# Second cross-attention stage reordered by tile, first weights and inputs requested earlier, three loops changed

## What was changed

- Load and fold: four first inputs of the fold (`ctx`, `wkv`, `wqo`, `bout`) live in tensors made earlier and are requested by ScalarE's queue while the tokens load.
- First cross: the loop is written out. Normalisation goes from VectorE to ScalarE, and the division by the sum from VectorE to GpSimd.
- Second cross: its weights are requested in the bitnet stage. Each slot turns one tile, six slots ahead; normalisation goes from VectorE to ScalarE; the reciprocal of 512 columns is made in two halves; the keys' low parts are made on GpSimd; the order of the setup changes.
- MLP: the first layer's weights are requested before the second cross stage; the others inside the stage. Turns and projections alternate. The ring of residual tiles is 4 deep instead of 8, that of `xs` 12 instead of 16.
- Attention: the loop is written out; only the last columns of the stacks are zeroed, part of it by VectorE, which also builds the first item's queries.

```diff
@@ cross_stage
-                slots(pe, [(4, turn_p), (1, turn_x), (2, logits), (4, project)], TILES)
+                in_order([(4, turn_p), (1, turn_x), (2, logits), (4, project)])
...
+                def norm(n, k):                                   # scalar
+                    x_turned.room(act, n, 2)
+                    act.activation(xn[:, k], G["X"][:, bass.ds(n, 1), :].rearrange("p o d -> p (o d)"), ACT.Identity,
+                                   scale=G["RSTD"][:, bass.ds(n, 1)], bias=nb[:, bass.ds(n, 1)]).then_inc(xn_ready.sem, 1)
-                slots(act, [(4, high_p), (1, high_x), (3, exps), (2, logit)], TILES)
+                in_order([(0, norm), (4, high_p), (1, high_x), (3, exps), (2, logit)])
...
+                def divide(n, k):                                 # gpsimd
+                    inverse_ready.done(pool, n + 1)
+                    pool.tensor_tensor(heads(S[:, k]), heads(S[:, k]), wide(ri[:, k]), ALU.mult).then_inc(probs_ready.sem, 1)
-                slots(pool, [(0, shift)], TILES)
+                in_order([(1, divide), (0, shift)])
...
@@ second_cross_stage
-        if i == 0 and g + 1 < GROUPS:
-            uses += [("x", GT * (g + 1) + j) for j in range(GT)]
-        if i in (1, 2) and g + 1 < GROUPS:
-            uses.append(("q", KC * (g + 1) + i - 1))
+        if s + 6 < TILES:
+            uses.append(("x", s + 6))
+        if i >= 2 and g + 1 < GROUPS:
+            uses.append(("q", KC * (g + 1) + i - 2))
...
-                for dst, src in ((ctx[:], "ctxT"), (wk[:], "l1_wk"), (bk[:], "l1_bk")):
-                    sp.dma_start(dst, D[src]).then_inc(k_in, 16)
...
@@ bitnet_stage
+                for w in C:
+                    sp.dma_start(C[w][:], D[w if w in ("ctxT", "mask2") else "l1_" + w]).then_inc(coming_in, 16)
+                sp.wait_ge(coming_in, 16 * len(C))
...
@@ mlp_stage
-                    if valid(s):
-                        for n in tiles(s):
-                            turn(n)
-                    if valid(s - 2):
-                        for n in tiles(s - 2):
-                            project(n)
+                    for i in range(GT):
+                        if valid(s):
+                            turn(GT * s + i)
+                        if valid(s - 2):
+                            project(GT * (s - 2) + i)
...
@@ attention_stage
-        for t in range(2):
-            body(t, t, 0, t > 0, False)
-        with eng.Fori(0, (ITEMS - 4) // BUFS) as i:
-            for u in range(2, 2 + BUFS):
-                body(i * BUFS + u, u % BUFS, i + u // BUFS, True, True)
-        for t in range(ITEMS - 2, ITEMS + 2):
-            body(t, t % BUFS, t // BUFS, t <= ITEMS, True)
+        for t in range(ITEMS + 2):
+            body(t, t % BUFS, t // BUFS, 0 < t <= ITEMS, t > 1)
...
-                for m in (ks[:], qs[:], mask_a[:], zero[:]):
+                for m in (zero[:], ks[:, :, :, :, 3 * HD:], mask_a[:]):
                     pool.memset(m, 0.0).then_inc(zeroed, 1)
...
@@ request_first_fold (new; called in the load stage)
+    act.dma_start(F["ctx"][:], D["ctxT"]).then_inc(F["ctx_in"], 16)
+    act.dma_start(F["wkv"][:], D[L + "_wk"][:, :, 0:RP * P]).then_inc(F["wkv_in"], 16)
+    act.dma_start(F["wqo"][:], D[L + "_wqT"][:, 0:RP, :]).then_inc(F["wqo_in"], 16)
+    act.dma_start(F["bout"][:], D[L + "_bout"]).then_inc(F["bout_in"], 16)
```

More of the change, by code:

```diff
@@ L251, in _ @@
             def _(sp):
[L252 to L258, removed]
+                for r in range(1, 4):
                     at = (r % 2) * RP
-                    if r:
-                        sp.wait_ge(proj, RP * r)
+                    sp.wait_ge(proj, RP * r)
                     sp.dma_start(wkv[:], D[L + ("_wk", "_wv")[r // 2]][:, :, at * P:(at + RP) * P]).then_inc(wkv_in, 16)
-                    if r:
-                        sp.wait_ge(fold, ends[r - 1])
+                    sp.wait_ge(fold, ends[r - 1])
                     sp.dma_start(wqo[:], D[L + ("_wqT", "_wout")[r // 2]][:, at:at + RP, :]).then_inc(wqo_in, 16)
@@ L386, in cross_stage @@
 def cross_stage(nc, G, D, L, F):
-    second = L == "l1"
-    scale = 0.25 if second else 0.125
+    scale = 0.125
     with stage(nc, "cross_" + L) as (sb, ps, sem):
@@ L444, in logits @@
                             m = mm3(pe, sc[k][h][:], xh[:, k, c, :], xl[:, k, c, :], ah, al,
-                                    c == 0, c == KC - 1 and not second)
-                        if second:
-                            m = pe.matmul(sc[k][h][:], ones[:], F["ROW"][:, bass.ds(b, 1), cols, :], start=False, stop=True)
+                                    c == 0, c == KC - 1)
                         m.then_inc(logits_made.sem, 1)
@@ L587, in _ @@
-                slots(v, [(4, low_p), (1, low_x), (3, normalise), (2, maximum), (0, norm), (4, finish)], TILES)
-                out_used.done(v, 2 * TILES if second else TILES)
+                    out_made.done(v, n + 1)
+                    v.scalar_tensor_tensor(x, po[:], G["GATE"][:, 0:1], x, ALU.mult, ALU.add).then_inc(out_ready.sem, 1)
+                    out_ready.done(v, n + 1)
+                    v.bn_stats(G["STAT"][:, bass.ds(n, 1), :].rearrange("p o s -> p (o s)"), x).then_inc(out_used.sem, 1)
@@ L590, in _ @@
+                in_order([(4, low_p), (1, low_x), (3, total), (2, maximum), (4, finish)])
+                out_used.done(v, TILES)
             @block.sync
             def _(sp):
[L592 to L604, removed]
@@ L607, in second_cross_stage, with second_cross_tensors, sb @@
-def second_cross_stage(nc, G, D):
+                sp.dma_start(maski[:], D["mask1"]).then_inc(mask_in, 16)
+def second_cross_tensors(nc, mem):
+    def sb(what, shape, dt=F32):
+        return mem.enter_context(nc.sbuf_tensor(f"l1_{what}", shape, dt))
+    W = {w: sb(w, [P, KC, DIM]) for w in ("wk", "wv", "wq")}
+    W.update({"ctxT": sb("ctx", [P, KC, BATCH * KEYS]), "bk": sb("bk", [P, KC]), "bq": sb("bq", [P, KC]), "mask2": sb("mask", [P, BATCH * KEYS], I32)})
+    return W
+def second_cross_stage(nc, G, D, W):
@@ L765, in _ @@
                     m.then_inc(k_made, 1)
-                pe.wait_ge(v_in, 32)
+                pe.wait_ge(wql_ready, 1)
+                for m8 in range(KC):
+                    queries(m8)
                 pe.wait_ge(ctx2_ready, 2)
@@ L858, in _ @@
                         copy_p(s - 2)
-                    if g + 1 < GROUPS:
-                        if i == 0:
-                            for j in range(GT):
-                                high_x(GT * (g + 1) + j)
-                        if i in (1, 2):
-                            high_q(KC * (g + 1) + i - 1)
+                    if i >= 2 and g + 1 < GROUPS:
+                        high_q(KC * (g + 1) + i - 2)
+                    if s + 7 < TILES:
+                        normalise(s + 7)
             @block.gpsimd
@@ L935, in copy_p, with inverse @@
                     v.tensor_copy(pt[:, g % 2, 4:8, i * P:(i + 1) * P], tp[1][:].rearrange("p (q t) -> p q t", q=4)).then_inc(p_copied_dve, 1)
-                def divide(u):
-                    g, m8 = divmod(u, KC)
+                def inverse(u, half):
+                    cols = slice(half * GC // 2, (half + 1) * GC // 2)
                     v.wait_ge(weighted, u + 1)
@@ L941, in divide @@
                         v.wait_ge(attended, u)
[L942 to L943 removed]
+                    v.reciprocal(inv[:, cols], asum[:, cols]).then_inc(inverse_halves, 1)
+                def divide(u):
+                    g, m8 = divmod(u, KC)
+                    v.wait_ge(inverse_halves, 2 * u + 2)
                     if g >= 2:
@@ L955, in finish @@
                     v.bn_stats(G["STAT"][:, n, :], out[:, n % OUT]).then_inc(stats_done, 1)
-                for n in range(GT):
-                    normalise(n)
-                v.wait_ge(k_in, 48)
+                v.scalar_tensor_tensor(nb[:], G["MEAN"][:], -1.0, G["RSTD"][:], ALU.mult, ALU.mult).then_inc(nb_ready, 1)
+                v.tensor_scalar(mk.rearrange("p b k -> p (b k)"), maski[:], 0.0, None, ALU.not_equal).then_inc(mk_ready, 1)
+                v.wait_ge(wqh_ready, 1)
+                v.tensor_tensor(wql[:], wq[:], wqh[:].bitcast(F32), ALU.subtract).then_inc(wql_ready, 1)
+                for i in range(GT):
+                    low_x(i)
+                v.wait_ge(mk_ready, 1)
+                for m8 in range(KC):
+                    v.wait_ge(k_made, m8 + 1)
+                    v.scalar_tensor_tensor(km[:, m8], tp[m8][:, 0:CK], bk[:, m8:m8 + 1], mk.rearrange("p b k -> p (b k)"),
+                                           ALU.add, ALU.mult).then_inc(km_ready, 1)
                 for c in range(KC):
@@ L980, in _ @@
                         v.tensor_tensor(vp[rows, b, :, HD * e:HD * (e + 1)], half((av, asum)[b % 2][rows, 0:DIM], e),
-                                        half(bv[rows, :], e), ALU.add).then_inc(vp_ready, 1)
-                v.wait_ge(wqh_ready, 1)
```

(75 more changed lines are left out.)

320 lines of the change are left out of this document (152 added, 168 removed).

## The computation

```python
# x: (4, 1024, 256), ctx: (4, 64, 256), 16 heads
x = x + tanh(g_xattn[0]) * cross0(layernorm(x), ctx)     # heads of 64, softmax over 64 keys, @ Wout + bout
x = x + tanh(g_ffn[0])   * bitnet(layernorm(x))          # quantised linear, depthwise conv, silu, linear
x = x + tanh(g_xattn[1]) * cross1(layernorm(x), ctx)     # below
x = x + tanh(g_ffn[1])   * block(layernorm(x))           # RMS norm, causal self attention, 4-expert MoE

def cross1(x, y):                                         # heads of 16
    Q, K, V = heads(x @ Wq + bq), heads(y @ Wk + bk), heads(y @ Wv + bv)
    p = softmax(where(mask == 0, -1e9, Q @ K.T / 4))      # 16 heads x 64 keys = 1024 columns
    x1 = layernorm(x + (p @ V) @ Wo + bo) * g1 + be1
    return layernorm(x1 + relu(x1 @ W1 + b1) @ W2 + b2) * g2 + be2
```

## The kernel as it stood

| what | value |
|---|---|
| median of 3 executions | 2715.91 us (2704.46 to 2717.08) |
| the profiled execution, its own time | 2713.19 us |
| its span | 2711.5 us |
| busy, share of the span | TensorE 79%, VectorE 68%, ScalarE 42%, GpSimd 20% |
| first cross, 203 to 271 us | TensorE busy 66.78 of 68.00, VectorE 62.61, GpSimd 20.40, granted clock 1.00 |
| second cross, 746 to 813 us | TensorE busy 55.80 of 67.00, VectorE 50.83, granted clock 0.90 |
| MLP, 1017 to 1085 us | TensorE busy 61.33 of 68.00, VectorE 46.38, granted clock 0.92 |
| attention, 1559 to 1627 us | TensorE busy 67.64 of 68.00, VectorE 56.32, granted clock 1.00 |
| tokens `X<-in_x` | four requests of 1024 KB, 9.7 us from issue to landing (median) |

### Its profile

One profiled execution on the slowest core, in us unless ns is written; L12 is line 12 of the kernel. 1 busy time (PEld: TensorE's weight loads), 2 busy tenths in 40 slices (PEclk: granted clock), 3 DMA queues, 4 the chain that ended last, 5 costly groups with the idle time before them and its releaser, 6 DMA issues. The chain is left out here.

```text
span 2711.5 us, 43094 instructions
## 1 busy us (share of the span) xinstructions
PE 2151.7 (79%) x13674; PEld 1602.3 (59%) x13674; DVE 1836.3 (68%) x3151; ACT 1143.0 (42%) x2260; POOL 534.8 (20%) x645
## 2 busy tenths in 40 slices
PE   4799925554788579956479999999783999999997
PEld 2588814333555368845345555555362888888886
DVE  5699879986677666659668787787174454554543
ACT  2455426441544244415317676677483222222221
POOL 3423200000333133323433333331110000000000
PEclk9999968776888889979869999999695999999998
DMA  3000000000000210003411111110143000000001
GB/s 122 8 0 0 0 31 0 1 0 26 1 20 18 74 43 13 1 16 132 139 34 42 42 42 41 41 41 17 31 157 133 9 17 17 16 17 16 17 1 63
DMA packets 105507, 97.71 MB, mean 36 GB/s; under 512 B 8416, under 2 KB 92128, under 8 KB 104800
## 3 DMA queue, kind: packets, MB, share of 16 engines
q1 hardware_dynamic: 104016, 92.41, 10.9%
q10 hardware_dynamic: 1296, 2.76, 0.3%
HBM read 57.00 MB, written 38.01 MB: 35 GB/s over the span
## 5 line engine op out<-in xcount | busy, mean ns | idle before, releaser
L2254 DVE TENSOR_REDUCE attention_negmax<-attention_psum_a 128x2 f32<-128x1024 f32 (+3 forms) x384 | 354.8, 952 | 79.3 <-PE attention_psum_a L2168 52.4
L2290 ACT ACTIVATE attention_weights<-attention_psum_b 128x512 f32<-128x512 f32 (+3 forms) x768 | 321.8, 498 | 131.3 <-PE attention_psum_b L2194 129.7
L2759 ACT ACTIVATE moe_hf<-moe_psum_hidden 128x512 f32<-128x512 f32 x176 | 104.5, 599 | 315.0 <-PE moe_psum_hidden L114 304.2
L2194 PE MATMUL attention_psum_b<-attention_qT,attention_kT 64*128 64x512 f32 (+3 forms) x768 | 213.2, 421 | 3.9 <-ACT attention_weights L2290 2.5
L2162 PE MATMUL attention_psum_a<-attention_kT,attention_qT 64*128 64x512 f32 (+3 forms) x768 | 176.2, 407 | 18.1 <-DVE attention_negmax L2254 7.3
L2194 PEld LDWEIGHTS attention_psum_b<-attention_qT,attention_kT 64*128 64x128 f32 x768 | 104.9, 190 | 120.2 <-ACT attention_weights L2290 85.7
L2208 PE MATMUL attention_psum_pv<-attention_weights,attention_v_in 128*32 128x512 f32 (+3 forms) x1536 | 167.7, 517 | 1.0 <-POOL attention_weights L2112 0.9
L2112 POOL TENSOR_SCALAR_AFFINE_SELECT attention_weights<-attention_weights 128x512 f32<-128x512 f32 x128 | 81.2, 634 | 397.4 <-ACT attention_weights L2290 397.4
L2796 DVE CAST moe_A_high<-moe_hf 128x512 fp32r<-128x512 f32 x128 | 54.5, 426 | 129.1 <-ACT moe_hf L2759 128.8
L2162 PEld LDWEIGHTS attention_psum_a<-attention_kT,attention_qT 64*128 64x128 f32 x768 | 88.7, 191 | 65.3 <-issue 17.7
L2778 DVE SCALAR_TENSOR_TENSOR X<-moe_psum_out,WT,X 128x192 f32 x128 | 53.3, 416 | 85.1 <-PE moe_psum_out L114 85.1
(11 more groups left out here) (444 smaller groups left out, 6651.3 us busy)
## 6 DMA issues: line engine op xcount, KB each, us to landing
qkv<-qkv_out SPq DMA_DIRECT2D x32, 512.0 KB, 2.9
attention_qk_in<-qkv SPq DMA_DIRECT2D x16, 512.0 KB, 4.2
attention_v_in<-qkv SPq DMA_DIRECT2D x16, 512.0 KB, 4.1
xf_turned<-after_xs SPq DMA_DIRECT2D x32, 256.0 KB, 2.0
moe_xs<-xf_turned SPq DMA_DIRECT2D x8, 1024.0 KB, 6.2
X<-in_x SPq DMA_DIRECT2D x4, 1024.0 KB, 9.7
residual<-cross_l_out SPq DMA_DIRECT2D x32, 128.0 KB, 1.7
mlp_r<-residual SPq DMA_DIRECT2D x32, 128.0 KB, 2.0
```

What stands on the lines that cost most here:

```text
L2194: pe.matmul(bank[:, 0:cols.stop - cols.start], kT[q, k, h // 2, j * P:(j + 1) * P], qT[q, k, h // 2, cols], start=True, stop=True).then_in ...
L2254: v.tensor_reduce(nm[:, f, i, 2 * p:2 * p + 2], ring_a[x % 2][:, :, 0:n_cols], AX.X, ALU.max, negate=True)\
L2290: act.activation(pt[:, x % PT, h, lo:HALF], ring_b[(k + y) % 3][:, 0:HALF - lo], ACT.Exp).then_inc(b_read.sem, 1)
L2759: act.activation(hf[:, j % 2], hid[u % RING][:], ACT.Gelu).then_inc(act_read.sem, 1)
```

## On the chip

New time over old: 0.9663, so faster.

The changed kernel takes 2620.6 us (median of four executions, 2618.86 to 2632.0), against 2714.05 us before in the same session. The ratio is 0.9663, with a 95% interval of 0.9645 to 0.9681. That is 93 us less. The profiled execution took 2621.28 us, and its span is 2619.6 us.

What follows compares the result with a forecast made beforehand. The prediction took the kernel as a chain of stages with barriers between them, so gains in different stages add: 26 + 10 + 12 + 6 + 9 + 3 + 3 = 69 us, of which 60 kept, giving 2656 us; range 2615 to 2700.

Steps and rivals of the forecast that it cites:

- second cross: steady part: Second cross stage: spreading one turn into each slot removes most of TensorE's 36.6 us of waits, normalisation leaves VectorE; 26 us.
- second cross: setup and early weights: Second cross stage: weights arriving during the stage before remove the 10.5 us wait, and the setup is reordered; 10 us.
- MLP: steady part: MLP: interleaving turns with projections returns half of the 24.0 us that turns waited in eight waits; 12 us.
- MLP: first inputs: MLP: early first layer and two vectors instead of seven requests return part of the 16.7 us input wait; 6 us.
- start of attention: Attention's start: GpSimd's zero fills, the first 5.22 us, shrink to a quarter and VectorE builds the first queries; 9 us.
- inside attention: Inside attention: TensorE is already dense, so unrolling gives 3 us at most.
- first fold: First fold: its inputs compete with 4 MB of tokens for the DMA engines, paying back most of the overlap; 3 us.
- first cross: First cross stage: with the divide on GpSimd a tile's chain takes about 6.9 us, TensorE stays the limit; 0 us.
- TensorE is back to back here: First cross stage: TensorE was held to be the limit already and to stay it, so a gain of 0 us.
- The forecast's way to a slower kernel: First cross stage: GpSimd's two passes slow to about 3.5 us each, 32 tiles lose 85 us, end near 2740; slower 0.05.
- unrolling gives 3 us at most: Inside attention: writing out the loop gains little because TensorE is already dense; at most 3 us.
- part of a removed wait usually reappears: Whole kernel: the reason for keeping 60 us of the 69 us sum, as waits return at the next limit.

## Looking back

### Why the direction held and the sum came out too small

The forecast was 2656 us, 58 to 60 us less than before; 93 us came off. Its main mechanism held: about half of the gain is TensorE turns that no longer come four in a row. (A turn is TensorE's transposition of a tile, which VectorE then reads.) With the turns of the second cross stage grouped again, that stage went from 253.1 to 278.2 us; with those of the MLP grouped again, the MLP went from 230.9 to 250.4 us; and the interleaving alone, put into the old kernel, took the MLP from 255.7 to 236.9 us. The two regroupings together cost 45 us. The reason: TensorE turned four tiles through two banks, and each turn waited until VectorE had read the bank two turns earlier, while nothing else stood in TensorE's order. With one turn among other products, VectorE's part is mostly done by the time the next is due.

| term of the forecast, us less | forecast | measured |
|---|---|---|
| second cross: steady part | 26 | 21.2 |
| second cross: setup and early weights | 10 | 6.0 |
| MLP: steady part | 12 | 20.6 |
| MLP: first inputs | 6 | 4.2 |
| start of attention | 9 | 8.5 |
| inside attention | 3 | 16.0 |
| first fold | 3 | 3.4 |
| first cross | 0 | 9.0 |
| not named (bitnet, qkv, end) | 0 | 3.0 |

The measured column is taken from the two profiled executions and adds up to 91.9 us. The setup runs to GpSimd's first pass over scores, 37.9 us into the stretch before and 31.9 after; the first inputs are their longest wait, 16.1 us before and 11.9 after; a steady part is what remains of its stretch. No run moved the early requests or the fills at the start of attention by themselves, so these terms rest on the two traces alone. As the forecast had it, the tokens land later beside the fold's inputs, 12.2 us after their request instead of 9.7.

The step that failed outright is "TensorE is back to back here", said of the first cross stage. TensorE was marked busy 66.78 of 68.00 us there, but its period of 7.16 us was set by a chain on three other engines (the softmax's sum, inverse, division, maximum, shift, exponent), whose durations of 1.22, 0.25, 1.23, 1.21, 2.06 and 1.06 us add up to 7.03 and, with the handoffs, to the period. The forecast put the chain's new length, 6.9 us, beside the old one, 7.16, and did not ask why the period was exactly the chain. Moving the division to GpSimd took the maximum out of the chain, since it now runs beside the division, and TensorE's own rate appeared: 6.75 us per tile, without a gap in ten tiles. With the division alone put back on VectorE, the period was 7.01 us. The missing 0.15 us is GpSimd's pass for the shift. In the kernel before it took 2.06 us in the 30 tiles in which VectorE's normalisation began 0.10 us ahead of it, and 1.90 in the two without; with the normalisation on ScalarE it takes 1.91.

The forecast's way to a slower kernel, two GpSimd passes per tile that slow to 3.5 us each, did not come: they took 1.91 us. The Trainium skill, in "Perfetto Trace Analysis", section "Optimizing Scalar/DVE Operations", warns that moving work between VectorE and GpSimd "might not help", as the two share a port; here it helped by 0.26 us per tile, and no pass got longer. The two do hold each other up elsewhere in these traces. In the second cross stage before, a normalisation that VectorE began 0.43 us into a GpSimd pass took 1.62 us instead of 0.40; and at the start of attention after, GpSimd's passes over the first keys take 1.57, 1.59 and 1.48 us while VectorE builds the queries, where they took 1.04, 1.26 and 1.04 us before. The latter did not delay the first turn, which waited longer for a DMA.

The second step that failed is "unrolling gives 3 us at most", argued from a stretch between loop edges in which TensorE was busy 67.64 of 68 us. The three edges lay in other stretches: items of 34.9, 36.7 and 36.5 us among ones of 32.6, which makes 10 us. 6.8 of them are three pauses of TensorE, and the rest goes with the clock, which fell to 0.50 behind two of the pauses. Since each item of the written-out code takes 0.2 us longer, 7 us are left net. With the loop put back into the changed kernel, attention's middle took 18 us more: pauses of 10.4 us, and the lower clock behind all three.

A further 9.8 us of attention's 16.0 came in its last 50 us, where the code is the same, and they are luck as far as the traces can tell. TensorE's clock fell to 1.2 GHz there in all nine kernels that were profiled, within 2 us of the last item's first mask. In three of them it was back at 2.4 GHz after about 7 us, and that end took 39.8 to 40.8 us; in six it was back after 31 to 34 us, and the end took 47.6 to 49.8. Both kinds came with the loop and without it. The changed kernel was profiled with a short end and the one before with a long one, so this part of the gain cannot be claimed for the change; without it the two traces are 82 us apart (91.9 less 9.8). One of the four executions of the changed kernel took 2632.0 us at a mean granted clock of 0.907, and three took 2618.9 to 2621.3 at 0.913 to 0.916, which would fit a long and a short end; only one of the three was profiled. What decides between the two is open. The Trainium skill, in "TensorE: Matmul & The Clock Gate", section "What's actually happening", says that the point at which the clock switches varies by ±500 ns; the 8 to 10 us here are far more.

The MLP's steady part was mis-sized, 12 us against 20.6: the forecast took half of the 24.0 us of waits as a gain and no clock. All waits of the steady groups went, 2.27 us per group, and 1.7 us per group came on top, since the granted clock had been 0.94 over a group and became 1.00: it had fallen to 0.50 behind each wait. The same held in the second cross stage, where 2.0 of 4.6 us per group are the clock (0.89 to 1.00). The Trainium skill, in "TensorE: Matmul & The Clock Gate", section "HAM oscillation — how this bites in real kernels", tells of DMA waits of 3 to 5 us between bursts that put the clock back each time; these groups agree, in the MLP with waits of 2.1 to 2.3 us for VectorE.

In the second cross stage the forecast was too high by 9 us. TensorE keeps 3.0 us of idle time per group there: 0.9 and 1.35 us in which the shared banks are still full (of a turned tile, or of an earlier output product), and 0.75 us for the queries' low part. The setup gained 6 us, not 10; it kept that gain with the turns grouped again, when GpSimd's first pass came 30.5 us into the stretch. Normalisation off VectorE was named as a part of the 26 us; it is worth 3.4 us if VectorE makes the tile one slot earlier (stage 256.5 us), and 36 us if VectorE makes it last in the slot before it is wanted (288.9 us). The keeping back of 9 us because "part of a removed wait usually reappears" was not borne out in the sum.

### What to carry to other kernels

Where a ring of two buffers is filled four times in a row, the engine that empties it sets the pace; put other work between, and count the clock that the waits cost as well as the waits. Before an engine is called the limit because it is marked busy, add up the chain through the other engines and compare it with the period: if the two agree, shorten the chain and see whether the period follows. An engine that has time to spare can still be late: what another engine wants first should not stand last in its order. And before a gain is credited to an edit, look at the same instructions in several traces: 8 to 10 us came and went at one place without any edit.

### What was not expected of the hardware

- GpSimd's pass over 128x1024 took 2.06 us when VectorE's normalisation over 128x256 had begun 0.10 us earlier, and 1.90 us without it; begun 0.43 us into such a pass, the normalisation took 1.62 us instead of 0.40, and the pass stayed at 1.90.
- A loop edge in attention cost 2.1 to 2.4 us of TensorE in the kernel before, with the clock at 1.2 GHz behind two of three, and 3.1 to 3.7 us, with the clock at 1.2 GHz behind all three, when the same loop stood in the changed kernel. The cause of the longer pauses is open.
- The end of attention, the same instructions each time, took about 40 or about 48 to 50 us, and the time for which TensorE's clock stayed at 1.2 GHz went with it.
